# Routing with fewer operations, residuals of rows 4 to 11 through TensorE, and the last two partial sums of rows 7 to 11 turned and added by TensorE

**Profiler page.** The page is one execution under the profiler, slowest core; times in us unless marked ns, Lnnn a source line. Parts: engine busy times, 40 slices in busy tenths (PEclk is TensorE's granted clock), DMA queues, the critical chain, the costliest instruction groups (busy, mean ns, idle before and its releaser), DMA issues.

```text
span 120.0 us, 2094 instructions; the slowest of 8 cores (118.1 to 120.0 us)
## 1 busy us (share of the span) xinstructions
PE 111.7 (93%) x558; PEld 87.3 (73%) x558; DVE 99.1 (83%) x377; ACT 81.5 (68%) x227; POOL 76.2 (64%) x104
## 2 busy tenths in 40 slices
PE   3999799999899999999999998999999999978676
PEld 2488477888677887788888785749978788845455
DVE  0486999998999999998885579566699998899881
ACT  4655467899786877536469778745957997953750
POOL 7605579644769897899879457450423368899160
PEclk9999999999999999999999999999999999999999
DMA  2999900000000000000000000000000000000003
GB/s 61 191 227 275 346 27 0 5 0 3 0 0 0 3 0 0 3 5 0 0 0 0 0 0 5 0 0 3 0 5 3 0 0 0 0 0 0 0 0 88
DMA packets 2330, 3.75 MB, mean 31 GB/s; under 512 B 264, under 2 KB 1032, under 8 KB 2320
## 3 DMA queue, kind: packets, MB, share of 16 engines
q1 hardware_dynamic: 2320, 3.63, 11.0%
HBM read 3.37 MB, written 0.26 MB: 30 GB/s over the span
## 4 chain that ended last, share of the span: by engine, by line
PE 70%; DVE 12%; DMA 6%; ACT 4%; issue 3%; SPq 2%; POOL 1%; DVEq 0%; ACTq 0%
PE h L906 17%; PE h L911 16%; PE h L910 16%; DMA w_raw<-w 6%; DVE gated L1095 2%; DVE chosen L1040 2%; PE bank_T L885 2%; ACT gated L723 1%; SPq L537 1%; PE bank_T L807 1%; PE bank_G L885 1%; ACT gT_rows L679 1%; PE h L920 1%; DVE is_second L1034 1%; DVE w_raw L970 1%
## 5 line engine op out<-in xcount | busy, mean ns | idle before, releaser
L596 POOL TENSOR_TENSOR gated<-gated 128x512 f32<-128x512 f32 x33 | 42.5, 1299 | 10.8 <-ACT gated L723 6.0
L747 ACT ACTIVATE gate<-h 128x256 f32<-128x256 f32 x96 | 35.5, 384 | 14.5 <-PE h L911 13.9
L906 PE MATMUL h<-w_h,xT_h 128*128 128x512 f32 x96 | 40.5, 422 | 1.6 <-DVE gated L1095 1.2
L910 PE MATMUL h<-w_l,xT_h 128*128 128x512 f32 x96 | 37.9, 395 | 0.0
L911 PE MATMUL h<-w_h,xT_l 128*128 128x512 f32 x96 | 37.9, 395 | 0.0
L1095 DVE SCALAR_TENSOR_TENSOR gated<-h,comb,gate 128x256 f32<-128x256 f32 x56 | 25.0, 472 | 2.2 <-ACT gate L747 1.6
L906 PEld LDWEIGHTS h<-w_h,xT_h 128*128 128x128 f32 x96 | 18.1, 188 | 7.4 <-DVE gated L1095 2.4
L911 PEld LDWEIGHTS h<-w_h,xT_l 128*128 128x128 f32 x96 | 18.0, 188 | 4.4
L910 PEld LDWEIGHTS h<-w_l,xT_h 128*128 128x128 f32 x96 | 18.1, 189 | 2.9
L723 ACT ACTIVATE gated<-gated,comb 128x256 f32<-128x256 f32 x34 | 16.6, 509 | 0.4 <-DVE comb_sum L1082 0.4
L1091 DVE TENSOR_TENSOR gated<-h,gate 128x256 f32<-128x256 f32 x40 | 15.7, 414 | 0.8 <-ACT gate L747 0.6
(11 more groups left out here) (252 smaller groups left out, 215.1 us busy)
## 6 DMA issues: line engine op xcount, KB each, us to landing
w_raw<-w SPq DMA_DIRECT2D x8, 256.0 KB, 7.1
params_rows<-params SPq DMA_DIRECT2D x1, 641.5 KB, 9.1
ident_x<-x SPq DMA_DIRECT2D x1, 256.0 KB, 7.5
out<-ident_x SPq DMA_DIRECT2D x4, 64.0 KB, 1.6
ident_x<-x SPq DMA_DIRECT2D x1, 200.0 KB, 2.6
ident_x<-x SPq DMA_DIRECT2D x1, 128.0 KB, 7.0
last_raw<-w_last SPq DMA_DIRECT2D x1, 16.0 KB
```

The source lines that it names most:

```text
L596: ins = pool.tensor_tensor(g[:, 0:2, :], g[:, 0:2, :], g[:, e:e + 2, :], ALU.add)
L747: wait._wait_ge(act.activation(gate[:, b % RING, :], h_bank[b % RING][:, H:2 * H], ACT.Sigmoid), h_done, b + 1).then_inc(gate_done, 1)
L906: ins = pe.matmul(to, xT_h[:, r, :], w1_h[:, e, :], start=True, stop=False)
L910: pe.matmul(to, xT_h[:, r, :], w1_l[:, e, :], start=False, stop=False)
```

**Old kernel.**

| what | value |
|---|---|
| time, median of 3 runs | 122.34 us (121.84 to 122.34) |
| profiled execution, its own time | 121.49 us |
| its span on the slowest core (core 2) | 120.0 us |
| spans of the 8 cores | 118.1 to 120.0 us |
| granted TensorE clock, all cores | 1.000 |
| busy: TensorE, VectorE, ScalarE, GpSimd | 111.7, 99.1, 81.5, 76.2 us |
| busy TensorE in 40 to 60 us | 20.00 us |
| busy TensorE in 60 to 80 us | 19.06 us |
| busy TensorE in 100 to 110, 110 to 120 us | 8.68, 6.97 us |
| the chain that ended last: TensorE, VectorE, DMA, ScalarE | 70%, 12%, 6%, 4% |

**Task.**

```python
def ffn(x, Wg, W1, b1, Wo, bo):              # 8 experts, 2 chosen for each token
    gate_scores = softmax(x @ Wg.T)
    topk_val, topk_idx = top_k(gate_scores, 2)
    topk_val = topk_val / (topk_val.sum(-1) + 1e-9)
    comb = (one_hot(topk_idx, 8) * topk_val[..., None]).sum(-2)
    for e in range(8):
        a, b = split(x @ W1[e].T + b1[e], 2)          # 256 columns each
        out += ((a * sigmoid(b)) @ Wo.T + bo) * comb[..., e:e + 1]
    return out

def attn(x, ...):                            # one head of 128, causal
    out = softmax(mask(q @ k.T / sqrt(128))) @ v
    return layer_norm(out + v, gamma, beta) @ Wfc + bfc

# x: (4, 1024, 128), all float32
x = x + 0.5 * ffn(layernorm(x))
x = x + attn(layernorm(x))
x = x + 0.5 * ffn(layernorm(x))
```

**Modification.** The router multiplies by the high and the low half of its weights in two matmuls that add up in PSUM, where one matmul of 16 columns and a reduction by VectorE stood; VectorE reads the logits from PSUM. Both places are compared in one operation, both sums of exponentials are one reduction, and the weights and their sum are one product. For rows 4 to 11 the residual is added by a matmul of the identity by the tile, and the bias times the weights' sum is added when the result is read out. For rows 7 to 11 `gT` multiplies the last two partial sums by the identity and adds them in PSUM. The tables of the stages lose `lg` on VectorE, `g_total 7` to `11`, `resid 4` to `11` and ScalarE's `bo 8` to `11`, and are else the same.

```diff
@@ -66,9 +66,10 @@
-TOTAL_DVE = [2, 3, 4, 5, 6, 7, 11]
-RESID_DVE = [0, 1, 2, 3, 4, 5, 6, 7]
-RESID_POOL = [r for r in range(ROWS) if r not in RESID_DVE]
+TOTAL_DVE = [2, 3, 4, 5, 6]
+TOTAL_PE = [7, 8, 9, 10, 11]
+RESID_PE = [4, 5, 6, 7, 8, 9, 10, 11]
+RESID_DVE = [r for r in range(ROWS) if r not in RESID_PE]
@@ -445,19 +443,19 @@
+        is_place = sb("is_place", [P, ROWS, 2, E])
+        exp_z = sb("exp_z", [P, ROWS, 2 * E + 2])
+        comb_z = sb("comb_z", [P, ROWS, E + 2])
+        comb, comb_sum = comb_z[:, :, 0:E], comb_z[:, :, E + 1]
@@ -607,15 +605,6 @@
-            def residual(r):
...
-                if r in SLOT_ROW:
-                    wait.wait_ge(*free("fc", SLOT_ROW.index(r)))
-                else:
-                    wait.wait_ge(x_done[x_load_of(r)], 16)
-                wait._wait_ge(pool.tensor_tensor(resid[:, r, :], x[:, tile_of(r), :], resid[:, r, :], ALU.add),
-                        bo_done, turn(ACT_TURNS, "bo", r)).then_inc(resid_done, 1)
@@ -729,12 +718,6 @@
-            def bo_part(r):
...
-                wait.wait_ge(params_done, 16)
-                wait._wait_ge(act.activation(resid[:, r, :], bo_rows, ACT.Copy, scale=comb_sum[:, r:r + 1]),
-                        comb_done, turn(DVE_TURNS, "w6", group_of_row(r))).then_inc(bo_done, 1)
@@ -785,27 +768,45 @@
                 for r in range(lo, hi):
-                    at = (r - lo) * 2 * E
-                    wait._wait_ge(pe.matmul(to[:, at:at + 2 * E], xT_h[:, r, :], wg_hl[:, :], start=True, stop=False),
+                    part = to[:, (r - lo) * E:(r - lo + 1) * E]
+                    wait._wait_ge(pe.matmul(part, xT_h[:, r, :], wg_hl[:, 0:E], start=True, stop=False),
...
-                    last = pe.matmul(to[:, at:at + E], xT_l[:, r, :], wg_hl[:, 0:E], start=False, stop=True)
+                    pe.matmul(part, xT_h[:, r, :], wg_hl[:, E:2 * E], start=False, stop=False)
+                    last = pe.matmul(part, xT_l[:, r, :], wg_hl[:, 0:E], start=False, stop=True)
                 end(last, "lg", g)
...
             def gT(r):
...
+                if r in TOTAL_PE:
...
+                    at = E - 2 if r == ROWS - 1 else 0
+                    for c in range(HC):
+                        for half in range(2):
+                            if r == ROWS - 1:
+                                wait.wait_ge(last_done, half + 1)
+                            else:
+                                wait.wait_ge(sums_done, summed_by_pool.index(r) + 1)
+                            last = pe.matmul(to[:, c * P:(c + 1) * P], gated[:, nth_row(r) % G_RING, at + half, c * P:(c + 1) * P], ident,
+                                             start=half == 0, stop=half == 1)
+                    end(last, "gT", r)
+                    return
                 for c in range(HC):
...
-                                   *summed(r, total_pool, total_dve))
+                                   *summed(r, total_pool, total_dve, written))
                 end(last, "gT", r)
...
             def down(r):
...
+                if r in RESID_PE:
...
+                    ins = pe.matmul(to[:, 0:D], ident, x[:, tile_of(r), :], start=True, stop=False)
+                    wait._wait_ge(ins, *(free("fc", SLOT_ROW.index(r)) if r in SLOT_ROW else (x_done[x_load_of(r)], 16)))
                 for c in range(HC):
...
-                                             start=c == 0, stop=c == HC - 1), *free("gT", r))
+                                             start=c == 0 and r not in RESID_PE, stop=c == HC - 1), *free("gT", r))
                 end(last, "dn", r)
@@ -1005,40 +1006,39 @@
-            def logits_out(g):
...
-                lo, hi = FFN_GROUPS[g]
-                unit = ("lg", g)
-                parts = bank[BANK[unit]][:, 0:(hi - lo) * 2 * E].rearrange("p (t n e) -> p t e n", n=2, e=E)
-                wait._wait_ge(dve.tensor_reduce(logits[:, lo:hi, :], parts, AX.X, ALU.add), *full(*unit))\
-                    .then_inc(read_out[BANK[unit]], 1)
+            def logits_of(g):
+                lo, hi = FFN_GROUPS[g]
+                return bank[BANK["lg", g]][:, 0:(hi - lo) * E].rearrange("p (t e) -> p t e", e=E)
...
             def top_two(g):
...
+                logits = logits_of(g)
...
-                    chain.step(wait._wait_ge(dve.max(top8[:, r, :], logits[:, r, :]), *free("lg", g)), "top", g)
+                    chain.step(wait._wait_ge(dve.max(top8[:, r, :], logits[:, r - lo, :]), *full("lg", g)), "top", g)
...
             def below(g):
...
-                wait._wait_ge(dve.tensor_tensor(below_max[:, lo:hi, :], logits[:, lo:hi, :],
+                logits = logits_of(g)
+                wait._wait_ge(dve.tensor_tensor(below_max[:, lo:hi, :], logits,
...
-                    chain.step(dve.max_index(top_at[:, r, :], top8[:, r, :], logits[:, r, :]), "at", g)
+                    last = dve.max_index(top_at[:, r, :], top8[:, r, :], logits[:, r - lo, :])
+                last.then_inc(read_out[BANK["lg", g]], 1)
...
             def places(g):
...
+                n = hi - lo
...
-                for dst, place in ((is_first, 0), (is_second, 1)):
-                    chain.step(wait._wait_ge(dve.tensor_tensor(dst[:, lo:hi, :], expert_no[:, 0:hi - lo, :],
-                                                         top_at[:, lo:hi, place:place + 1].to_broadcast([P, hi - lo, E]),
-                                                         ALU.is_equal), *chain.of("at", g)), "places", g)
+                chain.step(wait._wait_ge(dve.tensor_tensor(is_place[:, lo:hi, :, :], expert_no[:, 0:n, None, :].to_broadcast([P, n, 2, E]),
+                                                     top_at[:, lo:hi, 0:2, None].to_broadcast([P, n, 2, E]), ALU.is_equal),
+                                   *free("lg", g)), "places", g)
...
             def choose(g):
...
-                chain.step(wait._wait_ge(dve.tensor_tensor(chosen[:, lo:hi, :], is_first[:, lo:hi, :], is_second[:, lo:hi, :],
-                                                     ALU.add), *chain.of("places", g)), "chosen", g)
+                chain.step(wait._wait_ge(dve.tensor_reduce(chosen[:, lo:hi, :], is_place[:, lo:hi, :, :].rearrange("p n k e -> p n e k"),
+                                                     AX.X, ALU.add), *chain.of("places", g)), "chosen", g)
@@ -1055,19 +1055,17 @@
-                chain.step(dve.tensor_reduce(z_all[:, lo:hi], exp_all[:, lo:hi, :], AX.X, ALU.add), "z_all", g)
...
             def weigh_3(g):
...
-                chain.step(wait._wait_ge(dve.tensor_reduce(z_top[:, lo:hi], exp_top[:, lo:hi, :], AX.X, ALU.add),
-                                   *chain.of("top_exp", g)), "z_top", g)
+                chain.step(wait._wait_ge(dve.tensor_reduce(both_z[:, lo:hi, :], exp_z[:, lo:hi, 0:2 * E].rearrange("p n (k e) -> p n k e", e=E),
+                                                     AX.X, ALU.add), *chain.of("top_exp", g)), "z", g)
...
             def weigh_4(g):
...
-                wait.wait_ge(*chain.of("z_all", g))
...
-                                   *chain.of("z_top", g)), "z_den", g)
+                                   *chain.of("z", g)), "z_den", g)
...
             def weigh_5(g):
@@ -1076,17 +1074,15 @@
             def weigh_6(g):
...
-                wait._wait_ge(dve.scalar_tensor_tensor(out=comb[:, lo:hi, :], in0=exp_top[:, lo:hi, :], scalar=0.5,
-                                                 in1=z_inv[:, lo:hi, None].to_broadcast([P, hi - lo, E]),
-                                                 op0=ALU.mult, op1=ALU.mult), *chain.of("z_inv", g))
-                dve.scalar_tensor_tensor(out=comb_sum[:, lo:hi], in0=z_top[:, lo:hi], scalar=0.5,
-                                         in1=z_inv[:, lo:hi], op0=ALU.mult, op1=ALU.mult).then_inc(comb_done, 1)
+                wait._wait_ge(dve.scalar_tensor_tensor(out=comb_z[:, lo:hi, :], in0=exp_z[:, lo:hi, E:2 * E + 2], scalar=0.5,
+                                                 in1=z_inv[:, lo:hi, None].to_broadcast([P, hi - lo, E + 2]),
+                                                 op0=ALU.mult, op1=ALU.mult), *chain.of("z_inv", g)).then_inc(comb_done, 1)
...
             def gate_products(b):
...
-                    wait.wait_ge(*summed(before(r, G_RING), total_pool, total_dve))
+                    wait.wait_ge(*summed(before(r, G_RING), total_pool, total_dve, written))
@@ -1109,7 +1105,10 @@
-                    chain.step(ins, "last", e)
+                    if e >= E - 2 and r in TOTAL_PE:
+                        ins.then_inc(last_done, 1)
+                    else:
+                        chain.step(ins, "last", e)
@@ -1137,10 +1136,12 @@
+                    ins = dve.tensor_tensor(x[:, tile_of(r), :], bank[BANK[unit]][:, 0:D], resid[:, r, :], ALU.add)
...
-                    wait.wait_ge(resid_done, turn(POOL_TURNS, "resid", r))
-                wait._wait_ge(dve.tensor_tensor(x[:, tile_of(r), :], bank[BANK[unit]][:, 0:D], resid[:, r, :], ALU.add),
```

(57 more changed lines are left out.)

**Estimate beforehand.** The prediction took TensorE to bound the kernel nearly everywhere. Added work of 2.3 us, less gains of 2.5 us, plus 0.9 us at the end gave +0.7 us, hence 123.0 us, range 121.2 to 124.2 us.

**Outcome.** Slower: a run takes 1.0% more time than it did.

The changed kernel took 123.38 us (median of 4 runs, 123.36 to 123.68) against 122.2 us (121.84 to 122.34): a ratio of 1.0102, 95% interval 1.0064 to 1.0139. It is slower by 1.2 us, inside the range of 121.2 to 124.2 us that was given. In some later runs the cores of one die had a lower granted clock and took longer (0.984 on two cores of one profile); ratios and beats leave these out.

What follows compares the result with a forecast made beforehand.

Steps and rivals of the forecast that it cites:

- The start: At the start, TensorE's 0.88 us wait behind VectorE's 1.25 us sum of the two places shrinks by a reduction: 0.7 us gained.
- the late waits: VectorE's second comparison, 1.32 us, precedes TensorE waits of 0.85 and 0.47 us; both waits go: 1.3 us gained.
- the work between the beats and at the end: TensorE's added matmuls between beats, less hidden time and smaller waits, cost 1.8 us; the line behind the last beat 0.9 us.
- TensorE bounds the kernel nearly everywhere: Whole kernel: TensorE is busy all 20 us from 40 to 60 us; relief of other engines pays only where it waits.
- the smaller waits: Unspecified smaller waits of TensorE go, without rows given for them: 0.5 us gained.
- Between the beats the added matmuls cost 2.7 us: Router matmuls 1.1 us, residual matmuls for rows 4 to 7 0.9 us, row 7's turn 0.7 us more: 2.7 us.
- the step with the 0.4 us: Between 60 and 80 us the residual's matmul runs while TensorE waits for a copy: 0.4 us off the added cost.
- At the end 0.9 us are lost: Behind the last beat, turns, products and the last turn in one line end after about 6.7 us, where it took 5.75.
- The other way: Strongest rival: VectorE, lighter by 8 us, starts beats earlier, added matmuls fall into gaps: 121.0 us; chance of faster 0.32.

**Why the prediction was right, and where its steps missed.**

The main cause of the 1.2 us is TensorE's added work, laid one behind the other where TensorE already set the pace. With both moves to TensorE taken out and the leaner routing kept, the kernel took 121.56 us where the full change took 123.38 us, and its beats and its end were 2.98 us shorter on every core. The leaner routing by itself is a gain (ratio to the kernel before 0.9941, 0.9913 to 0.9968); the moves to TensorE cost more than it brings. A beat is one expert of one row; the stretches below run from one beat's third matmul to another's.

The direction and the mechanism were right. That the sum came so near is luck in part: of the 0.7 us that it gave, the two slowest cores show 0.65 us, but by errors that cancel. The start and the late waits gave 1.0 us more than forecast (1.18 for 0.7 us, 1.85 for 1.3 us), and the work between the beats and at the end cost 1.0 us more (2.3 for 1.8 us, 1.36 for 0.9 us).

*TensorE bounds the kernel nearly everywhere, so its added work costs time and the other engines' relief does not.* Right from beat 47 on. VectorE lost 6.5 us of busy time and GpSimd 4.4 us; from beat 47 to 95 no stretch became shorter on an ordinary core. From beat 3 to 47 it was not so: see the smaller waits below.

*Between the beats the added matmuls cost 2.7 us, of which 0.4 us hide in a wait, and smaller waits give back 0.5 us: 1.8 us.* From beat 3 to 95 an ordinary core took 2.3 us more (93.52 to 95.82 us). The prices of the matmuls held (0.11 us a router matmul, 0.23 us a residual, 0.67 us more for a turn); the step with the 0.4 us was wrong, and the forecast gave no row for its 0.5 us. The forecast had the residual's matmul run while TensorE waits for ScalarE's copy of the turned sum. For row 7 it could not: it writes the PSUM bank from which ScalarE still copies, and started behind that copy (0.46 us of wait, then the matmul and the product). For row 6 it ran ahead of a wait of 0.52 us that stayed as long. With the residuals put back alone, beats 59 to 70 were 0.94 us shorter and the time 1.44 us. A wait that was not foreseen, 0.35 us, came in its place: the logits stay in their PSUM bank until VectorE has picked two places out of them. With the router and the logits' copy put back, beats 63 to 70 were 0.54 us shorter, 0.22 us of it the two router matmuls less.

The smaller waits gave back about 0.7 us, all of it between beats 3 and 47. Six rows' routers add 0.66 us to TensorE there, and the stretch still fell by 0.07 us (33.73 to 33.66 us). Behind the router of four rows TensorE had waited 0.33 us for VectorE; that wait is gone. The terms then close: 2.7 us of matmuls, none of it hidden on balance, 0.35 us of new wait, 0.7 us given back make the 2.3 us.

*At the start a wait goes, 0.7 us.* Right in kind, too small: beats 0 to 3 fell by 1.18 us on every core. VectorE's addition of two tiles of 128x16 had taken 1.25 us beside GpSimd's addition; as a reduction of one tile it takes 0.18 us. That edit alone made the kernel before faster by 0.9% (ratio 0.9879 to 0.9936) and beats 0 to 3 shorter by 1.08 us. The forecast left out that the first router's two added matmuls, 0.22 us, stand ahead of beat 0; net of them the start gained 0.96 us. The Trainium skill, "SBUF — State Buffer", section "Who interferes with whom", has the rule: a VectorE instruction with two SBUF inputs contends with a GpSimd instruction that reads SBUF, and one with at most one SBUF input, outside VectorE's two-port modes, does not. The traces agree, with 1.25 against 0.18 us here.

*Late in the kernel two waits of together 1.3 us go.* They went, but they were no property of the kernel: in the profiled execution they stood on two cores of eight, the slowest two. There, VectorE's comparison for the second place took 1.31 us and ended with GpSimd's addition, and elsewhere it took 0.15 us. With the single addition made a reduction in the kernel before, it was six cores of eight; with the whole leaner routing, none. So the slowest core gained 1.85 us that an ordinary core had never lost; this is the main reason why the time rose by 1.2 us where an ordinary core's beats and end rose by 2.4 us. The forecast read one core and took its luck for the rule.

*At the end 0.9 us are lost.* Right in kind, too small: 1.27 us (5.36 to 6.63 us from the last beat to the last product). Four turns of 0.89 us, three residuals of 0.22 us and the products stand in one line; the residual of row 10 waited 0.2 us for its bank on top. From the first turn's start to the last product's end the forecast had 6.7 us and core 0 took 7.11. The four turns and the first three products with their residuals were priced right (5.7 us, measured 5.77 with that wait); what was mis-sized is ScalarE's copy and the last product behind them, 1.0 us in the forecast and 1.34 us measured. With the turns taken back alone the end was 5.14 us, but the time 122.14 us, only 1.24 us less, as a load of instructions then fell onto the last store.

*The other way, that a lighter VectorE lets the added work fall into gaps, with 121.0 us.* It held from beat 3 to 47, where six rows' router matmuls cost nothing, and nowhere behind: the waits of TensorE stayed (0.53 us behind row 6's product, where 0.52 us stood before) or the added matmul had to wait itself (0.46 us for row 7), and no stretch from beat 47 to 95 became shorter on an ordinary core.

**What to carry to other kernels.**

Price a move onto the bounding engine at its full length, and look at which PSUM bank it writes: a matmul that could fill a wait cannot if the wait is for that very bank to be read. Before a small VectorE operation is blamed or praised, look at all cores: beside long GpSimd additions one with two SBUF operands took 0.15 or 1.3 us, by chance, and the reduction with a single operand 0.15 to 0.18 us on every core of every run here. Work at the end goes where an engine idles: here four sums moved from engines with room to the one that had to finish last.

**What the runs showed of the hardware that was not expected.**

A load of instructions during the run can cost as much as an edit. In the kernel with the leaner routing alone, cutting the matmuls that only keep TensorE awake into smaller pieces, 24 more instructions for the same columns, brought the last load from about 115.9 to 110.3 us, the last store's issue from up to 1.19 us back to 0.33 us, and the stretch behind the last product from 3.4 to 4.3 us down to under 3.0 us on every core. The time went from 121.56 us (ratio to the kernel before 0.9941, 0.9913 to 0.9968) to 120.1 us (ratio 0.985, 0.9749 to 0.995); these intervals overlap a little. That the load was for TensorE's program is inferred from that alone, and no run shows by what rule it moves: with the residuals or the turns put back it came at 111.2 to 112.4 and at 116.2 to 117.4 us.

TensorE's small matmuls cost 0.11 us each, with 8 columns as with 128. The Trainium skill, "TensorE: Matmul & The Clock Gate", section "Back-to-back issue gap", puts the spacing in a real kernel down to the weights' load and the matmul together, with about 81 ns for 128 columns. That both count agrees with 0.11 us for so unequal widths; the number here is the larger one, and it decides. A float32 turn by a plain matmul of the identity took two such entries, a transpose one: 0.22 us for a row's two transposes became 0.89 us for four matmuls.
